# TensorE pools all 28 image chunks as they are loaded, without row sums on GpSimd, in a new order of jobs

### What is the reference?

```python
pos = lax.conv_general_dilated(x, pos_w, (1, 1), 'SAME', ..., feature_group_count=C)
x = x + pos + pos_b[None, :, None, None]
feat = jnp.transpose(x, (0, 2, 3, 1))
blk = feat.reshape(Bx, nH, BS, nW, BS, C).transpose(0, 1, 3, 2, 4, 5)
blk = blk.reshape(Bx, nB, BS * BS, C).mean(axis=2)
scores = _lin(gelu(_lin(blk, s1_w, s1_b)), s2_w, s2_b)[..., 0]
_, idx = lax.top_k(scores, 4)
K_sel = jnp.take_along_axis(blk, idx[:, :, None], axis=1)
y_cmp = _mha(Q, blk, blk, ...)
y_sel = _mha(Q, K_sel, K_sel, ...)
y_win = windowed attention, 7x7 around each pixel, 8 heads of 16
g = softmax(_lin(_ln(Q), g_w, g_b))
y = g[..., 0:1] * y_cmp + g[..., 1:2] * y_sel + g[..., 2:3] * y_win + Q
t = depthwise 3x3 of _lin(y, pin_w); x1, x2 = split(t)
out = _ln(y + _lin(gelu(x1) * x2, pout_w))
```

### Which lines change?

- GpSimd's two jobs "pairs" are gone from its table. Their code moves into VectorE's program, where no table calls it.
- The tuple of chunk forms has four entries, so that TensorE pools all 28 chunks, each middle chunk with the same table (form 1). With four forms TensorE doesn't wait for the row sums, only for the transfer of the image.
- VectorE's convolution can be divided into steps; the table of steps holds two, as before.
- The order of all five engines and the bank of each TensorE job are new. TensorE has two more warm-up matmuls at the start ("fill2"), the four pool jobs stand before the second band's projections, the values' projections after the folds, and the first maxima after all of these. On the sync queue the load of the taps stands before parts 8, and the gate's rows go out and return earlier, the return ahead of shifts 2 and 3.

```diff
+CONV_STEPS = ((0, 0, 8), (1, 0, 8))
-CHUNK_FORMS = ((0, 0), (1, 1), (3, 2))
+CHUNK_FORMS = ((0, 0), (1, 1), (2, 1), (3, 2))
 PE_ORDER = table("""
-    conv0 gate_w0 conv1 conv2 conv3 conv4 query0 values0 conv5 key0 pool0 rest0 pool1 pool2 key1 rest1 pool3 values1 values2 block0 bias0 rank0 query1
-    logits0 logits1 index0 logits2 rest2 key2 chosen0 rest3 keys0 query2 query3 fold_b0 rest4 maxima0 key3 rest5 values3 maxima1 rest6 maxima2 fold_q0
...
+    fill2 conv0 gate_w0 conv1 conv2 conv3 conv4 key0 query0 pool0 rest0 pool1 rest1 pool2 pool3 key1 query1 key2 block0 query2 rest2 rank0 conv5 bias0
+    index0 rest3 query3 logits0 chosen0 logits1 keys0 logits2 rest4 fold_b0 fold_q0 rest5 fold_v0 key3 cscores0 rest6 fold_t0 values0 values1 cscores1
+    rest7 values2 maxima0 values3 maxima1 weights0 maxima2 maxima3 maxima4 mixed0 maxima5 turn0 maxima6 weights1 maxima7 maxima8 maxima9 mixed1 turn1
+    maxima10 scores0 maxima11 scores1 attend0 scores2 maxima12 scores3 attend1 scores4 attend2 scores5 attend3 turn2 scores6 maxima13 maxima14 scores7
...
 POOL_ORDER = table("""
-    setup0 pairs0 pairs1 features0 normalized0 normalized1 taps0 taps1 taps2 taps3 taps4 taps5 taps6 taps7 normalized2 normalized3 window0 window1 window2
+    setup0 features0 normalized0 normalized1 taps0 taps1 taps2 taps3 taps4 taps5 taps6 taps7 normalized2 normalized3 window0 window1 window2 rows0 window3
...
 SP_ORDER = table("""
-    ident0 image0 image1 weights0 masks0 row0 masks1 masks2 masks3 late_weights0 parts0 parts2 parts3 parts4 parts5 parts6 parts7 parts8 shift0 parts9
-    parts10 shift1 parts11 taps0 gate_out0 shift2 gate_in0 shift3 store0 store1""")
+    ident0 image0 image1 weights0 masks0 row0 masks1 masks2 masks3 late_weights0 parts0 parts2 parts3 parts4 parts5 parts6 parts7 taps0 parts8 parts9
+    gate_out0 parts10 parts11 shift0 shift1 gate_in0 shift2 shift3 store0 store1""")
...
-                if kind == "pairs":
-                    pool.wait_ge(sem(f"image_loaded{n}"), 16)
-                    lo, hi = ((0, HALF_CHUNKS), (HALF_CHUNKS, CHUNKS))[n]
-                    x4 = XT[0:CHUNK, C * lo:C * hi].rearrange("p (y j c) -> p y j c", j=BLOCK // 2, c=C)
-                    g.tensor_tensor(x4[:, :, 1, :], x4[:, :, 1, :], x4[:, :, 2, :], ALU.add).then_inc(sem("row_pairs"), 1)
```

More of the change, by code:

```diff
@@ L116 @@
 PE_ORDER = table("""
-    conv0 gate_w0 conv1 conv2 conv3 conv4 query0 values0 conv5 key0 pool0 rest0 pool1 pool2 key1 rest1 pool3 values1 values2 block0 bias0 rank0 query1
-    logits0 logits1 index0 logits2 rest2 key2 chosen0 rest3 keys0 query2 query3 fold_b0 rest4 maxima0 key3 rest5 values3 maxima1 rest6 maxima2 fold_q0
-    rest7 maxima3 fold_v0 maxima4 turn0 fold_t0 maxima5 maxima6 maxima7 cscores0 maxima8 scores0 turn1 scores1 attend0 scores2 attend1 scores3 cscores1
-    attend2 scores4 attend3 maxima9 attend4 scores5 scores6 scores7 maxima10 attend5 scores8 weights0 attend6 maxima11 attend7 scores9 mixed0 turn2
@@ L121 @@
[L121 to L124, removed]
@@ L125 @@
-    hidden3 products1 products2 products3 products4 products5 products6 products7 norm0 norm1 variance0 variance1""")
-ACT_ORDER = table("""
[L127 to L132, removed]
+    fill2 conv0 gate_w0 conv1 conv2 conv3 conv4 key0 query0 pool0 rest0 pool1 rest1 pool2 pool3 key1 query1 key2 block0 query2 rest2 rank0 conv5 bias0
@@ new lines @@
+    index0 rest3 query3 logits0 chosen0 logits1 keys0 logits2 rest4 fold_b0 fold_q0 rest5 fold_v0 key3 cscores0 rest6 fold_t0 values0 values1 cscores1
+    rest7 values2 maxima0 values3 maxima1 weights0 maxima2 maxima3 maxima4 mixed0 maxima5 turn0 maxima6 weights1 maxima7 maxima8 maxima9 mixed1 turn1
+    maxima10 scores0 maxima11 scores1 attend0 scores2 maxima12 scores3 attend1 scores4 attend2 scores5 attend3 turn2 scores6 maxima13 maxima14 scores7
+    attend4 scores8 maxima15 attend5 scores9 attend6 scores10 attend7 scores11 turn3 cscores2 scores12 attend8 scores13 attend9 cscores3 attend10 scores14
@@ new lines @@
+    attend11 scores15 attend12 attend13 scores16 attend14 scores17 attend15 scores18 scores19 attend16 attend17 scores20 attend18 scores21 attend19
+    project0 scores22 attend20 scores23 attend21 scores24 attend22 scores25 attend23 scores26 project1 attend24 scores27 attend25 scores28 attend26
+    weights2 attend27 scores29 attend28 scores30 project2 attend29 mixed2 attend30 scores31 weights3 attend31 hidden0 hidden1 mixed3 project3 products0
+    products1 products2 products3 hidden2 hidden3 products4 products5 products6 products7 norm0 variance0 norm1 variance1""")
@@ new lines @@
+ACT_ORDER = table("""
+    start0 identities0 diag0 diag1 diag2 gate_w0 feature_rows0 band0 split0 split1 parts1 split2 band1 band2 split3 score_hidden0 table0 split4
+    feature_rows1 band3 split5 split6 squares0 squares1 split7 squares2 fold_q0 split8 fold_v0 gate_std0 split9 gate_exp0 split10 fold_t0 value_rows0
+    cexp0 value_rows1 split11 value_rows2 cexp1 value_rows3 weights0 weights1 exp0 exp1 exp2 exp3 exp4 exp5 exp6 exp7 exp8 exp9 exp10 out0 exp11
+    reciprocal0 exp12 exp13 cexp2 exp14 exp15 cexp3 exp16 exp17 out1 exp18 exp19 exp20 exp21 reciprocal1 exp22 exp23 exp24 exp25 out2 exp26 reciprocal2
+    exp27 exp28 weights2 exp29 exp30 exp31 weights3 out3 reciprocal3 middle0 table1 middle1 products0 products1 products2 products3 middle2 gelu0 gelu1
+    middle3 products4 products5 products6 products7 square0 gelu2 gelu3 table2 deviation0 square1 deviation1""")
@@ L133 @@
 DVE_ORDER = table("""
[L134 to L137, removed]
+    conv0 conv1 means0 block0 rank0 centre0 bias0 index0 chosen0 logits0 keys0 logits1 fold_b0 logits2 gate_shift0 cshift0 gate_norm0 cgate0 cshift1
@@ L138 @@
+    maxima0 maxima1 cgate1 maxima2 maxima3 maxima4 turn0 maxima5 maxima6 mixed0 maxima7 maxima8 maxima9 turn1 mixed1 maxima10 maxima11 maxima12 turn2
+    maxima13 maxima14 maxima15 turn3 spread0 cshift2 cshift3 cgate2 cgate3 shares0 spread1 project0 shares1 spread2 project1 shares2 project2 mixed2
+    spread3 shares3 mixed3 project3 taps0 gated0 gated1 taps1 gated2 gated3 normalized0 normalized1""")
 POOL_ORDER = table("""
-    setup0 pairs0 pairs1 features0 normalized0 normalized1 taps0 taps1 taps2 taps3 taps4 taps5 taps6 taps7 normalized2 normalized3 window0 window1 window2
@@ L140 @@
-    rows0 window3 rows1 second0 second1 second2 second3 second4 second5 second6 second7""")
+    setup0 features0 normalized0 normalized1 taps0 taps1 taps2 taps3 taps4 taps5 taps6 taps7 normalized2 normalized3 window0 window1 window2 rows0 window3
+    rows1 second0 second1 second2 second3 second4 second5 second6 second7""")
 SP_ORDER = table("""
-    ident0 image0 image1 weights0 masks0 row0 masks1 masks2 masks3 late_weights0 parts0 parts2 parts3 parts4 parts5 parts6 parts7 parts8 shift0 parts9
@@ L143 @@
-    parts10 shift1 parts11 taps0 gate_out0 shift2 gate_in0 shift3 store0 store1""")
+    ident0 image0 image1 weights0 masks0 row0 masks1 masks2 masks3 late_weights0 parts0 parts2 parts3 parts4 parts5 parts6 parts7 taps0 parts8 parts9
+    gate_out0 parts10 parts11 shift0 shift1 gate_in0 shift2 shift3 store0 store1""")
 BANKED = [job for job in PE_ORDER if job[0] not in ("rest", "attend", "fill") and not (job[0] == "conv" and job[1] % 3) and not (job[0] == "pool" and job[1])]
 BANK = dict(zip(BANKED, map(int, (
-    "7447554017457124573552450752052507520420475452505452402472042504270245054540454245454245454145757574"
@@ L147 @@
-    "1420275755471"))))
+    "7447507510230430757475051474042502042704240247204254054574024505457054745454545754545754045705757404"
+    "0404075757454"))))
 WNAMES = ("wq2", "wk2", "wv2", "s1", "wk0", "wv0", "wk1", "wv1", "wq0", "wq1", "pj0", "pj1")
@@ L1019, in _ @@
                 if kind == "conv":
[L1020 to L1026, removed]
+                    run_of, first, last = CONV_STEPS[n]
+                    runs = D_RUNS[run_of]
+                    if first == 0:
+                        dve.wait_ge(sem("c1"), 1)
+                        dve.wait_ge(sem(f"x_loaded{run_of}"), 16)
+                        for r, run in enumerate(runs):
+                            ve.tensor_scalar(rows_of(run), XQ[:, run[0]:run[1], 0:FS], c1[:, 9:10], v(V_POSB), ALU.mult, ALU.add).then_inc(sem(f"pos{run_of}{r}"), 1)
+                    for k in range(first, last):
+                        dy, dx = TAPS[SIDE_TAPS[k]]
                         for r, (lo, hi) in enumerate(runs):
@@ L1029, in _ @@
                             dst = rows_of((lo, hi))[:, ro:, co:]
[L1030 to L1040, removed]
+                            dve.wait_ge(sem(f"pos{run_of}{r}"), k + 1)
+                            ve.scalar_tensor_tensor(out=dst, in0=XQ[:, lo + ro + dy:hi + dy, co + dx:FS + dx], scalar=v(V_POSF + SIDE_TAPS[k]), in1=dst, op0=ALU.mult, op1=ALU.add).then_inc(sem(f"pos{run_of}{r}"), 1)
+                    if last == len(SIDE_TAPS):
+                        for r in range(len(runs)):
```

(13 more changed lines are left out.)

### What did one profiled run look like?

How to read it: one execution, slowest core, us unless ns; L and a number is a source line. 1 busy time by engine, 2 the same in 40 slices (tenths; PEclk the granted TensorE clock), 3 DMA queues, 4 the chain that set the end, 5 groups by cost and what they waited for, 6 DMA issues and landing times. The chain is left out here.

```text
span 134.9 us, 2671 instructions; the slowest of 8 cores (118.4 to 134.9 us)
## 1 busy us (share of the span) xinstructions
PE 113.5 (84%) x940; PEld 82.2 (61%) x940; DVE 82.7 (61%) x200; ACT 68.4 (51%) x144; POOL 53.4 (40%) x102
## 2 busy tenths in 40 slices
PE   6897459999999987987999539997999799998950
PEld 2496159877856554544666425565787679996510
DVE  0699930025949979899892101998132899996123
ACT  2754508337698840745655126785580341526370
POOL 8902990000000000060500799999306943577200
PEclk9999985569999999999999995999559999999999
DMA  3999999991155353432668007000000000000003
GB/s 87 227 221 249 268 178 173 195 187 45 37 148 159 75 157 96 106 80 58 41 71 247 2 5 126 4 0 7 2 0 5 0 0 0 0 0 0 0 0 119
DMA packets 12004, 11.38 MB, mean 84 GB/s; under 512 B 6264, under 2 KB 11000, under 8 KB 11752
## 3 DMA queue, kind: packets, MB, share of 16 engines
q1 hardware_dynamic: 10840, 9.93, 34.9%
q10 hardware_dynamic: 1152, 1.30, 3.9%
HBM read 6.65 MB, written 0.40 MB: 52 GB/s over the span
## 5 line engine op out<-in xcount | busy, mean ns | idle before, releaser
L490 POOL TENSOR_TENSOR Pn<-Ex,rg 121x392 f32<-121x392 f32 (+1 forms) x14 | 7.1, 542 | 42.2 <-DVE rg L1164 42.2
L952 ACT ACTIVATE P<-banks 126x480 f32<-126x480 f32 (+5 forms) x32 | 14.0, 452 | 16.6 <-PE banks L774 15.5
L1208 DVE SCALAR_TENSOR_TENSOR AC<-banks,XQ,AC 128x336 f32<-128x336 f32 (+5 forms) x32 | 16.9, 604 | 1.4 <-ACT AC L968 1.4
L813 PEld LDWEIGHTS banks<-D,WT 128*128 128x128 f32 x96 | 15.9, 189 | 1.8 <-issue 1.8
L813 PE MATMUL banks<-D,WT 128*128 128x224 f32 (+1 forms) x96 | 16.3, 329 | 0.7 <-POOL D L545 0.7
L880 ACT ACTIVATE pk<-banks,XQ 128x232 bf16<-128x232 f32 (+3 forms) x24 | 11.8, 541 | 9.9 <-PE banks L644 9.2
L774 PE MATMUL banks<-Q,K 128*128 128x120 bf16 (+5 forms) x128 | 10.5, 207 | 5.4 <-DMA Q<-nT 4.9
L1121 DVE TENSOR_REDUCE wn<-banks 128x4 f32<-128x784 f32 (+2 forms) x16 | 13.7, 885 | 1.7 <-PE banks L756 1.7
L774 PEld LDWEIGHTS banks<-Q,K 128*128 128x128 bf16 x128 | 6.5, 99 | 10.3 <-DMA Q<-nT 5.6
L627 PE MATMUL banks<-cst,XT 112*128 112x84 f32 (+1 forms) x42 | 8.7, 393 | 3.4 <-POOL XT L471 3.4
L627 PEld LDWEIGHTS banks<-cst,XT 112*128 112x128 f32 x42 | 8.8, 310 | 4.4 <-issue 4.2
(11 more groups left out here) (195 smaller groups left out, 226.7 us busy)
## 6 DMA issues: line engine op xcount, KB each, us to landing
K<-pk SPq DMA_DIRECT2D x16, 122.5 KB, 2.4
XT<-in_dwr SPq DMA_DIRECT2D x1, 1152.0 KB, 12.6
Q<-pk SPq DMA_DIRECT2D x16, 58.0 KB, 2.1
XT<-in_xt SPq DMA_DIRECT2D x1, 896.0 KB, 8.1
K<-in_cmask SPq DMA_DIRECT2D x3, 245.0 KB, 12.3
XT<-in_xt SPq DMA_DIRECT2D x1, 672.0 KB, 10.1
W<-in_wts SPq DMA_DIRECT2D x1, 672.0 KB, 12.9
K<-pk SPq DMA_DIRECT2D x6, 96.2 KB, 2.4
```

What stands on the lines that cost most here:

```text
L490: g.tensor_tensor(dst, src, by, ALU.mult).then_inc(sem("c_norm"), 1)
L813: last = mm(o(C, zn, zn * at0).rearrange("p (r x) -> p r x", x=OUT), WT[:, dx, part, C * grp:C * (grp + 1)], D[h][:, part, :, dx:dx + OUT] ...
L952: a(P[n % 4][0:keys, 0:m], bank(BANK["scores", n], keys, m), ACT.Exp, scale=SCALE).then_inc(sem("w_exp"), 1)
L1208: ve.scalar_tensor_tensor(out=dst, in0=src, scalar=v(V_DW + 9 * grp + t), in1=dst, op0=ALU.mult, op1=ALU.add).then_inc(sem(f"side_taps{grp ...
```

### What were the times without the change?

| | |
|---|---|
| device time, median of 3 | 137.25 us (137.12 to 138.48) |
| profiled execution, its own time | 136.77 us |
| its span, slowest core (5) | 134.9 us |
| spans of cores 0 to 7 | 133.5, 131.6, 129.2, 118.4, 123.7, 134.9, 118.9, 129.4 us |
| mean granted clock, cores 0 to 7 | 0.914, 0.925, 0.940, 0.998, 0.956, 0.924, 0.998, 0.943 |
| TensorE busy | 113.5 us (84%) |
| VectorE, ScalarE, GpSimd busy | 82.7, 68.4, 53.4 us |
| core 5, clock at 20 to 25 and 25 to 30 us | 0.50, 0.58 |
| core 5, clock at 80 to 90 and 90 to 103 us | 0.83, 0.74 |

### What was predicted before the run?

Bound early by TensorE's wait for a row sum and the clock fall after it: 137.25 - 7.6 + 1.6 = 131.2 us, or 137.25 - 16.5 + 1.6 = 122.4 without the second drop; predicted 125.0, range 120.5 to 131.5.

### Did it help?

The change took the kernel from 137.38 us to 130.03 us (medians of four runs each; the runs after lay between 127.76 and 130.93 us).

What follows compares the result with a forecast made beforehand.

Steps and rivals of the forecast that it cites:

- main cause: First 30 us, slow cores: TensorE waits for the first GpSimd row sum, 5.47 us on core 5; its clock falls to 1.2 GHz.
- The size of the first gain: Path to the block means: pooling at about 14 us on every core takes about 7.6 us off the slow cores.
- The extra matmuls: TensorE's pooling: 7 more chunks of two matmuls, at 0.12 us each, add some 1.6 us.
- The step that failed: Near 80 to 100 us: most of the second clock drop, which follows late bands, goes too; 122.4 us if all goes.
- core gap of 16.5 us: Whole difference between cores 5 and 3; what the early stretch leaves of it comes from a clock drop near 80 to 100 us.
- The prediction's warning: Mid-kernel: gate and block work before first maxima, and taps' load before band parts, idle TensorE; second drop grows, 139 us.
- the 125 us of the prediction: Whole kernel: most of the second clock drop goes, but one core may keep a short drop.
- the 131.2 us: Whole kernel if nothing else changes: 137.25 less 7.6 for the earlier means, plus 1.6 for added matmuls.

### Why was the prediction right in its main cause and 5 us too low?

**The main cause of the gain.** The 130.03 us lie in the predicted range, near its upper end. The prediction said that the first GpSimd row sum made TensorE idle and halved its clock, and that pooling straight from the image would end both. That is so, and it is the main cause of the measured gain: with the sums taken away alone, in the old order, the kernel took 131.70 us against 139.60 (0.943), and with the new order alone and the sums kept it took 137.11 (0.985, interval 0.975 to 0.995). The cores of the kernel before say the same: five had a first sum of 5.47 to 5.96 us and spans of 129.2 to 134.9 us, three had none over 1.63 us and spans of 118.4 to 123.7 us. With the sums put back into the new order the first lasts 6.12 us on core 5, and the clock is 0.50 from 20 to 30 us.

The prediction gave as the reason that the image lands during VectorE's convolution taps on core 5 and sooner on core 3. That is inexact, since on core 3 the sum began during the taps too. These are rows of the kernel before, core 3 and then core 5:

```profile
10.24 8.13 DVE L1031 SCALAR_TENSOR_TENSOR FP<-XQ,FP 128x248 f32<-128x248 f32 x16
10.89 1.35 POOL L471 TENSOR_TENSOR XT<-XT 112x512 f32<-112x512 f32 x1 [4.11 <-DMA XT<-in_xt]
...
10.76 6.37 DVE L1031 SCALAR_TENSOR_TENSOR FP<-XQ,FP 128x248 f32<-128x248 f32 x16
...
12.77 6.42 POOL L471 TENSOR_TENSOR XT<-XT 112x512 f32<-112x512 f32 x2 [6.08 <-DMA XT<-in_xt]
...
18.34 2.25 PE L627 MATMUL banks<-cst,XT 112*128 112x63 f32 x12 [3.39 <-POOL XT L471]
```

On core 3 VectorE gave way: its longest tap took 1.50 us where most take 0.47, and the 16 taps took 8.13 us. On core 5 the taps kept their pace, 6.37 us, and the sum gave way: it ended at 18.24 us, after the last tap at 17.13, and TensorE had waited 3.39 us for it. The Trainium skill, "SBUF — State Buffer", section "Who interferes with whom", says that a VectorE instruction with two SBUF inputs contends with a GpSimd instruction that reads SBUF, and that the order of issue decides which of them blocks; VectorE's taps are such instructions. The trace agrees that one of the two blocks, with the tap of 1.50 us and the sum of 5.47 us. But the sum was held for as long as more than ten taps take, and not for one instruction.

**The size of the first gain.** The means were to start 7.6 us earlier, at the 22.00 us of the fast core. That was well sized for the sums alone: with only them gone they start at 21.94 to 22.60 us. After the change they start at 19.10 to 19.96 us on all cores, 9.85 us earlier on core 5 (29.58 to 19.73), because the new order also puts the pooling ahead of the second band's projections. That no drop of the clock would be left there did not hold on four cores, which show 0.66 from 20 to 25 us. The extra matmuls were sized at 1.6 us, and that is what they cost at full clock: 56 in 1.91 + 1.91 + 2.79 = 6.61 us, against 5.05 us for 42 on the fast core before.

**The step that failed.** The prediction took the second stretch of low clock, 80 to 103 us, as a follow-up of the late start, and let most of the core gap of 16.5 us go with it. That stretch did go from its place, but not as a consequence of the first: with the sums alone removed, the bands came nearly as early as on core 3 before (the third shift was issued at 59.76 to 61.60 us against 59.59), and TensorE was still busy for only 3.19 us of the ten from 70 to 80 us on the slowest core. It stood 6.92 us for a shift row, a small transfer that was issued behind the store of the gate's rows, which are 847 single values of 4 bytes. The wait ended at 76.81 us, and the instruction that waits for the store alone was issued at 76.80; in the kernel before the two came at 79.81 and 79.83 us on core 5. The step also took core 3 for what every core would become. Core 3 had no such wait, and the way back behind its store was issued after 12.65 us; with the sums gone on all cores that took 13.9 to 19.2 us. That the stores of eight cores at the same time slow one another would fit this, but is not shown.

The new order moves the store ahead of the first shift, and since the bands come late for another reason, it costs nothing there: on core 4 the shift is issued 10.8 us behind the store, and no core waits for a shift. The Trainium skill, "DMA: Bandwidth & Descriptors", section "Queues, rings and completion order", has a rule that bears on this: a semaphore's increment "lands only after every earlier write from that SDMA engine". The pair 76.80 and 76.81 agrees with it, but on core 4 of the same run the wait for the shift ended at 73.05 us, 2.2 us ahead of the store's signal, so the two are not always tied.

**What took its place.** The prediction's warning was that gate and block work ahead of the first maxima might leave TensorE idle, and put 139 us on it. A part of that came true. VectorE's centring of the output weights now stands ahead of the bias job and waits up to 5.43 us for a load; TensorE idles for up to 4.90 us, and the clock is 0.51 to 0.62 from 30 to 40 us on all eight cores. The three cores with the shortest spans before the change lost by it, 118.4, 118.9 and 123.7 us against 127.0, 126.7 and 129.1. On core 5 the load was there in time and the clock still fell; there the three centring instructions alone kept the bias job back from 28.36 to 30.0 us. But the job is not by itself what the last 5 us hang on. With it moved back, the clock was 1.00 from 30 to 40 us on every core and the ratio to before stayed at 0.934 (0.920 to 0.948), because TensorE then waited up to 6.7 us for a shift behind the store. Only with both out of the way, the job later and the store in runs of 28 bytes, did the ratio fall to 0.895 (0.883 to 0.907), 124.23 us. So the 125 us of the prediction, which counted on one short drop at most, belong to a kernel without these two stalls; the change leaves a drop that begins at about 30 us and lasts to 44 us on core 4. And that 130.03 us lie so near the 131.2 us, which the prediction had for a kernel whose second stretch stays, is luck: that stretch went and this one came.

**What stays open.** With the sums alone removed, the wait for the shift was not one for the DMA engines' time: on the slowest core their share was 0.00 from 72 to 76 us, and the signals still came only at 76.80. In the new order with the centring job later the engines were occupied for 0.81 and 0.60 of the wait's first 4 us, and there the two can't be told apart. Cutting the taps' load to an eighth took the wait away on one core and shortened it on another, so the load has a part in it that was not measured by itself. Two waits of VectorE, 5.00 and 4.34 us, ended in the same stretches without a releaser that the profile names. The store was not moved to another queue, and the store in runs was tried neither in the old order nor without the centring job moved. For the old order its part is therefore read from the times of the signals alone.

### What carries over to other kernels?

Where cores that run the same program differ in time, compare their timelines: the first wait that only the late cores have is the one to price, together with the clock that falls after it. Here a wait of 3.39 us and the low clock behind it made the means 7.6 us late. But the quickest core is not yet what every core will become, since its later stages may be short only because the other cores are late. Do not let a later stretch of low clock go with the first before its own releaser is known; if a wait for a small transfer ends together with another transfer's signal, look at what was issued ahead of it. When jobs are reordered on an engine that takes them strictly in turn, put those that wait for a late load behind all that another engine needs.

### What did the runs show of the hardware that was not expected?

The instruction that waits for a store of 3.3 KB to memory, written as 847 single values of 4 bytes, was issued 11.3 to 19.2 us after the store, in the kernel before and in the one without the sums. In the longest case the DMA engines of that core moved next to nothing in the last 12 us of it, with a share of at most 0.09. In the new order, with the centring job later, the transfers behind it occupied 0.79 of the 16 DMA engines from 50 to 55 us at 42 GB/s; with as many values stored as runs of 28 bytes it was 0.17 at 43 GB/s, and TensorE's wait of 6.63 us was gone. A wait can also move through a kernel: taking away the 4.90 us at 30 us produced one of 6.63 us at 56 us, with the same time in the end. And where a GpSimd addition meets VectorE's chain of taps, one of the two gives way: the addition over 112x512 values took 1.35 us and the taps 8.13 us, or the addition 5.47 us and the taps 6.37 us. In the kernel before, the addition was the short one where it began 0.45 to 0.75 us after the first tap, and the long one from 1.52 us on; with the sums put back into the new order both outcomes occurred at 1.29 us.
